# Moving the running expert counts from GpSimd to VectorE in the routing stage of a mixture-of-experts kernel

### What is the reference?

```python
scores = jax.nn.softmax(jnp.einsum('bsd,ed->bse', x, Wg), axis=-1)
rw, sel = jax.lax.top_k(scores, TOPK)
routing_mask = jax.nn.one_hot(sel, E, dtype=jnp.int32).sum(2)
combined = batch_idx * E + sel.reshape(-1)
sorted_indices = jnp.argsort(combined)
x_sorted = xr[sorted_indices]
counts = routing_mask.sum(1)
```

### What does the change do?

The two additions into `MACC` leave GpSimd's program and stand in VectorE's, the first behind the subtraction that makes `SM`, the second behind the product that makes `ROW`. In GpSimd's program the subtraction `D21` that stood between them stays, and it waits for the fourth of the ten routing steps of its group in place of the tenth.

```diff
@@ GpSimd, pair(i)
                 m, on = i - 4, 4 <= i < NG + 4
                 if on:
-                    wait(g, S["routex"], 10 * m + 10)
-                    g.tensor_tensor(MACC[:, m % 2, 1, :], MACC[:, m % 2, 0, :], MASK[:, 0, 1, :], ALU.add)\
-                        .then_inc(S["macc"], 1)
+                    wait(g, S["routex"], 10 * m + 4)
                     g.tensor_tensor(D21[:, m * TG:(m + 1) * TG], M2v[:, :], M1v[:, :], ALU.subtract)\
                         .then_inc(S["d21"], 1)
-                    wait(g, S["macc"], 2 * m + 1)
-                    g.tensor_tensor(MACC[:, 1 - m % 2, 0, :], MACC[:, m % 2, 1, :], MASK[:, 1, 1, :], ALU.add)\
-                        .then_inc(S["macc"], 1)
@@ VectorE, pair(i)
                 m, on = i - 4, 4 <= i < NG + 4
                 if on:
+                    wait(dve, S["routex"], 10 * m + 10)
+                    V.tensor_tensor(MACC[:, m % 2, 1, :], MACC[:, m % 2, 0, :], MASK[:, 0, 1, :], ALU.add)\
+                        .then_inc(S["macc"], 1)
                     wait(dve, S["sig2a"], m + 1)
                     V.tensor_tensor(ROW[:, m % 3, 0:TPB, D:2 * D], ps[:, 4:6, 0:D], EQ[:, 0], ALU.mult)\
                         .then_inc(S["rowq"], 1)
+                    wait(dve, S["macc"], 2 * m + 1)
+                    V.tensor_tensor(MACC[:, 1 - m % 2, 0, :], MACC[:, m % 2, 1, :], MASK[:, 1, 1, :], ALU.add)\
+                        .then_inc(S["macc"], 1)
```

### What does the profiler show before the change?

The page is one execution under the profiler, slowest core; times in us unless marked ns, Lnnn a source line. Parts: engine busy times, 40 slices in busy tenths (PEclk is TensorE's granted clock), DMA queues, the critical chain, the costliest instruction groups (busy, mean ns, idle before and its releaser), DMA issues.

```text
span 1645.6 us, 44651 instructions
## 1 busy us (share of the span) xinstructions
PE 1579.6 (96%) x11915; PEld 1313.9 (80%) x11916; DVE 1202.9 (73%) x3341; ACT 1044.1 (63%) x2621; POOL 1037.9 (63%) x2341
## 2 busy tenths in 40 slices
PE   7999973999999999999999999999999999999889
PEld 6888852888888888888888888888888887888777
DVE  5999963777777777777777777777777777777623
ACT  3888871666666666666666666666666666666455
POOL 2477774566666666666666666666666666666533
PEclk9999985999999999999999999999999999999989
DMA  8677644122222222222222222222222222222166
GB/s 296 210 259 246 222 174 168 37 40 47 38 45 42 38 46 41 38 48 38 38 48 38 40 47 38 45 42 38 46 40 38 48 38 38 48 38 40 29 195 216
DMA packets 72410, 134.31 MB, mean 82 GB/s; under 512 B 9264, under 2 KB 30384, under 8 KB 71344
## 3 DMA queue, kind: packets, MB, share of 16 engines
q1 hardware_dynamic: 38080, 73.89, 15.5%
q0 software_dynamic: 29680, 51.53, 14.9%
q10 hardware_dynamic: 4608, 8.39, 1.3%
HBM read 62.97 MB, written 70.80 MB: 81 GB/s over the span
## 4 chain that ended last, share of the span: by engine, by line
PE 93%; POOL 2%; DMA 2%; issue 1%; ACT 1%; DVE 0%; SPq 0%; DVEq 0%; POOLq 0%; ACTq 0%
PE ps L796 14%; PE ps L523 14%; PE ps L747 8%; PE ps L766 6%; PE ps L787 6%; PE ps L731 5%; PE ps L784 5%; PE ps L722 5%; PE ps L763 4%; PE ps L773 4%; PE ps L739 4%; PE ps L823 3%; PE ps L775 3%; PE ps L618 2%; PE ps L637 2%; PE ps L550 1%
## 5 line engine op out<-in xcount | busy, mean ns | idle before, releaser
L469 POOL DMA_INDIRECT exp_d<-OV,IDO x135 | 229.3, 1698 | 60.2 <-issue 50.5
L796 PE MATMUL ps<-W,XT 128*128 x540 | 263.2, 610 | 1.1 <-ACT XT L962 0.9
L956 ACT ACTIVATE SG<-LS 128x256 f32<-128x256 f32 x135 | 56.3, 417 | 200.7 <-DVE LS L1387 200.7
L1370 DVE SCALAR_TENSOR_TENSOR ST<-SP_,CONT,ps 64x256 f32<-64x256 f32 x270 | 129.5, 479 | 51.8 <-PE ps L722 47.5
L443 POOL TENSOR_TENSOR FAC<-EF 128x2 f32<-128x2 f32 x135 | 26.5, 196 | 213.9 <-ACT EF L970 213.9
L747 PE MATMUL ps<-W,XT 128*128 x540 | 153.3, 407 | 0.0
L787 PE MATMUL ps<-KV,TM 128*128 128x64 f32 x1080 | 151.1, 263 | 0.0
L766 PE MATMUL ps<-SIN,AM 128*128 128x64 f32 x1080 | 150.3, 262 | 0.0
L984 ACT ACTIVATE SP_<-ST,FAC 128x256 f32<-128x256 f32 x270 | 122.5, 501 | 37.4 <-PE ps L787 37.2
L796 PEld LDWEIGHTS ps<-W,XT 128*128 128x128 f32 x540 | 92.8, 192 | 66.7 <-issue 66.7
L787 PEld LDWEIGHTS ps<-KV,TM 128*128 128x128 f32 x1080 | 143.2, 193 | 0.0
(11 more groups left out here) (236 smaller groups left out, 4676.0 us busy)
## 6 DMA issues: line engine op xcount, KB each, us to landing
X<-rows_d SPq DMA_DIRECT2D x135, 258.0 KB, 2.6
X<-in_x SPq DMA_DIRECT2D x32, 256.0 KB, 6.6
exp_d<-wtmp SPq DMA_DIRECT2D x8, 1024.0 KB, 7.8
W<-exp_d SPq DMA_DIRECT2D x32, 256.0 KB, 2.7
out<-W ACTq DMA_DIRECT2D x32, 256.0 KB, 2.4
W<-in_wfkvT SPq DMA_DIRECT2D x8, 768.0 KB, 6.7
CTX<-in_ctxT SPq DMA_DIRECT2D x16, 154.0 KB, 2.5
rows_d<-PADR SPq DMA_DIRECT2D x9, 258.0 KB, 3.4
```

The source lines that it names most:

```text
L469: g.indirect_dma_start(exp_d, bass.IndirectOffsetOnAxis(ap=IDO[:, w, :], axis=0), OV[:, w, :], None, compute_op=ALU.add).then_inc(S[f"d_o{ ...
L796: last = mm(ps[:, 6, :], XT[:, w, k, :], W[:, k, bass.ds(e * (3 * D), 2 * D)], start=(k == 0), stop=(k == KT - 1))
L1370: V.scalar_tensor_tensor(out=ST[q, :, :, h, :].rearrange("p a k d -> p (a k) d"), in0=SP_[q, w, :, :, h, :].rearrange("p a k d -> p (a k) ...
```

### How fast was the old version?

| what | value |
|---|---|
| time, median of 3 runs | 1647.34 us (1647.26 to 1647.52) |
| the profiled execution's own time | 1647.37 us |
| its span in the trace | 1645.6 us |
| mean granted TensorE clock | 0.98 |
| busy over the span: PE, DVE, ACT, POOL | 96%, 73%, 63%, 63% |

### Did it help?

About level: a run takes 0.16% less time than it did.

The median falls from 1647.53 to 1645.18 us over 22 runs each; the ratio is 0.9984, with a 95% interval from 0.9978 to 0.9990. The change gains 0.16%, about 2.35 us, by the interval 1.6 to 3.6 us. The profiled execution took 1644.09 us, with a span of 1642.3 us.

A forecast was written before the change was run, and what follows sets the result against it. TensorE was taken to bound the steady part of stage A, GpSimd's scatter issue the drain. Gains of 0.6 + 0.6 + 0.5 = 1.7 us gave 1645.6 us, range 1643.8 to 1647.3.

The forecast's parts named there:

- The steady part: Steady part of stage A: TensorE busy 30.00 of 30.00 us, so freeing GpSimd buys nothing and VectorE's additions fit; zero booked.
- the way to a slower kernel that had been named: VectorE, 93% busy, limits through its order of work; additions cost 0.34 us in 16 groups, 5.4 us, 1652.7 us; slower 0.06.
- GpSimd's two additions: Drain of stage A: removing them from GpSimd saves about 0.31 us each time the chain passes, twice, 0.6 us.
- The earlier passage, before 214 us: First of two places in the drain where the chain passes GpSimd's additions; about 0.31 us saved there.
- GpSimd's head start: Entry to the drain: GpSimd no longer waits for the masks, so it comes perhaps 0.6 us ahead; 0.6 us booked.
- Less traffic beside the last scatter: End of stage A: earlier counts free the padding writes some 4 us earlier, which may help the last scatter; 0.5 us.

### Why was the prediction right, and which term was mis-sized?

The main cause of the measured gain: with the counts on VectorE the last sums are ready some 4 us earlier, the padding writes that need them start earlier, and they are done sooner, so that the last scatter is no longer held up on busy DMA engines. From the issue of the last scatter to the first row load of stage B it took 4.45 us before and 3.08 us after. Held back artificially, with all else as changed, the padding writes brought that to 4.32 us and the kernel to 1646.81 us, against 1645.10 us for the changed kernel beside it. Those two medians differ by about as much as their noise, but the piece is steady: it was 3.08 to 3.13 us in all four traces with early padding and 4.32 to 4.45 us in all three with late padding. The Trainium skill ("DMA: Bandwidth & Descriptors", section "Issuing engines are not separate DMA queues") says that DMAs started by different engines interleave on the same 16 DMA engines; the traces agree: padding from SyncE and scatters from GpSimd together kept them 0.99 busy in the last 4 us ahead of 267 us before the change, and 0.80 after. From 264 to 268 us the padding had 43.1% of them before and 1.5% after.

Point by point:

- **The steady part was booked at zero: right.** TensorE is busy 90.00 of 90.00 us from 100 to 190 us in both traces, and a step takes 13.15 to 13.16 us in both, but for single steps up to 13.25. VectorE's busy time in that window rose from 82.55 to 84.12 us and cost nothing. So the way to a slower kernel that had been named, VectorE as the hidden limit at 5.4 us, did not occur. It was nearer than these numbers tell: with the additions on VectorE but GpSimd's old wait put back, the steps took 13.24 to 13.25 us.
- **GpSimd's two additions were booked at 0.31 us, twice: right in size, counted once too often.** The passage ahead of the last group's scatters shrank from 7.55 to 7.23 us, and with two additions that nobody waits for put back on GpSimd it took 7.56. The earlier passage, before 214 us, left nothing at the end.
- **GpSimd's head start was booked at 0.6 us: wrong.** GpSimd did enter the drain 0.47 us ahead of its old place: the first scatter of group 11 came at 206.03 in place of 206.73, of which 0.23 us is the earlier mark. But from the last product with `CTX`, a mark in the steady part, to the first scatter of group 14 it took 52.36 us before and 52.32 after. The lead was lost in between. The lines below are TensorE's two query and router products of the last group, before and then after: the first starts 0.58 us earlier and runs longer, so that the second starts only 0.27 us earlier, which is the earlier mark and 0.04 us.

```profile
236.52 3.55 PE L618 MATMUL ps<-WQG,YT 128*128 128x264 f32 x8
...
240.49 2.03 PE L637 MATMUL ps<-WQG,YT 128*128 128x264 f32 x8
```

```profile
235.94 3.86 PE L613 MATMUL ps<-WQG,YT 128*128 128x264 f32 x8
...
240.22 2.03 PE L632 MATMUL ps<-WQG,YT 128*128 128x264 f32 x8
```

  TensorE had just idled 4.25 us for the rows of that group, in both traces, and the granted clock of 230 to 240 us was 0.66 of full speed in both, a mean over stretches at 2.4 GHz and at 1.2 GHz. Full speed came back between 239 and 240 us in both (granted 0.69 and 0.67 there, 0.50 just before), so the group that started 0.58 us sooner did more of its work at 1.2 GHz.
- **Less traffic beside the last scatter was booked at 0.5 us: the right mechanism, the mis-sized term.** It was worth 1.37 us. The prediction set 4.11 us of landing at the end against 2.06 us for an earlier scatter, and took a quarter of the difference. The 2.06 us is not a landing: the chain had another 1.29 us of "issue" behind it before ScalarE started. Scatters issued from 214 to 224 us landed 2.7 to 2.8 us after their issue, so the last one stood 1.3 us above an undisturbed one, and about all of that was gained.
- **The sum was 1.7 us, and the first row load comes 1.81 us earlier, counted from the steady part (1.71 in a second execution).** Two errors cancel: 0.87 us too little on the landing, 0.76 us too much on the queue and the head start (1.2 booked, 0.32 + 0.04 + 0.08 measured). That the sum came out so near is luck in part. The median moved by 2.35 us, a little more than the traces explain, but its interval of 1.6 to 3.6 us includes 1.8. From the row load to the end the changed kernel took 1373.99 us in one execution and 1375.96 in another, and 1375.25 before, so a difference of that size between two single traces says nothing about the change.

What stays open: the changed kernel with GpSimd's old wait put back took 1647.25 us, 2.15 us more and no longer clearly faster than before (ratio 0.9993, interval 0.9984 to 1.0002), though its drain is unchanged. Longer steady steps show 0.74 us of it; the trace was another 1.59 us behind by 60 us, which no run ties to the edit. So the looser wait may be part of what the change gains, by keeping the steady steps short; how much is not shown.

### What carries over to other kernels?

When a stage ends with several writers that must all land, look at what shares the DMA engines with the last of them: work that is off the chain can still delay its landing, and making such work ready earlier was worth more here (1.37 us) than shortening the queue that issues the last write (0.32 us). Compare the time from issue to landing at the end with that of the same transfer in a quieter stretch, and book the difference, not a token. Take both from a view of landings: a piece of a chain with "issue" behind it may end ahead of the landing. A lead won early in a drain is only worth something if it outlives the next engine in the chain; follow it to the last link before adding it up.

### What did the runs show of the hardware?

A small VectorE addition with two operands in SBUF, the on-chip memory that holds the masks and the weights, can be held until a large GpSimd operation beside it ends. The 128x32 mask addition takes 0.18 us where it runs alone and 1.46 us when it starts with GpSimd's 128x768 weight fold, of 1.47 us; in the changed kernel one of the new 128x8 additions, 0.15 us otherwise, took 1.43 us that way, in the drain, where at most 0.17 us had been reckoned for each; no loss from it shows at the end. The Trainium skill ("GPSIMD Engine Reference", section "1. Specifications") says that GpSimd's interfaces to that memory are shared with VectorE and contended by VectorE instructions with two such inputs; the traces agree. The lines are this addition and the weight fold beside it, after the change. Such waits lie inside the recorded durations, so VectorE's busy share contains them. They were there before the change too: in five of the ten steps from 67 to 186 us the 128x32 mask addition took 1.24 to 1.45 us.

```profile
211.13 1.73 POOL L373 TENSOR_TENSOR W<-W,vtmp 128x768 f32<-128x768 f32 x1
211.45 1.43 DVE L1172 TENSOR_TENSOR MACC<-MACC,MASK 128x8 f32<-128x8 f32 x1
```
